# Two-pair attention of the last layer: projections two phases ahead, roots one ahead, key tiles in threes

### What is the reference?

```python
xn, ln = layernorm(context), layernorm(latents)       # the latents are the 1024 rows
q = ln @ W_q
kv = concatenate([xn @ W_kv, ln @ W_kv], axis=1)      # 77 context keys and 1024 own keys
qn = rmsnorm(q, q_gamma) * SCALE                      # over the 64 numbers of a head
kn = rmsnorm(k, k_gamma)
attn = softmax(where(mask, qn @ kn.T, -max))
out = (attn @ v) @ W_out + b_out
```

### What was edited?

`thirds` goes, and `plan64` itself places key tiles in threes for both attentions. For the one with `rms`: the projections q, k and c of phase `at + 2` come in the second half of phase `at` (those of phase 1 in the opening, where 16 filler matmuls go); the sums of squares and roots of phase `at + 1` come in the first third of phase `at`, its bf16 copies (`low`) in the last third of the first half; 2 max steps stand at the end of the first half and 16 in the second; normalising and turning of the rows of the second batch come earlier. The context's value tile moves from `V` to `Vc`, of which there are three, since it is now written two phases ahead. For the attention without `rms` the list of events stays nearly as it was.

```diff
-def thirds(phases, pairs, events, job, maxima, turn, sums, steps, waiting, ahead):
...
+def plan64(pairs, rms, ahead=()):
+
+    phases = B * pairs
     tiles = ((0, 1, 2), (3, 4, 5), (6, 7, NT))
-    first_room = (((1, 1, 1, 1), (1, 1, 1, 1), (1, 1, 1, 1)), ((2, 1, 1, 1), (2, 1, 1, 1), (2, 1, 1, 1)))
-    later_room = (((0, 0, 0, 0), (1, 1, 1, 1), (1, 1, 1, 1)), ((1, 1, 1, 0), (1, 1, 1, 1), (1, 1, 1, 0)))
-    end = (phases - 1, 1)
-    beside = {(0, 0, 0): [("norm", 2)], (0, 0, 1): [("xnorm", 2)], (0, 1, 0): [("norm", 3)], (0, 1, 1): [("xnorm", 3)],
-              (1, 0, 1): [("bias", 0)], (1, 1, 1): [("bias", 1)], (2, 0, 1): [("bias", 2)], (2, 1, 1): [("bias", 3)]}
+    if rms:
+        first_room = (((1, 1, 1, 1), (1, 1, 1, 1), (1, 0, 0, 0)), ((2, 1, 1, 1), (2, 1, 1, 1), (2, 1, 1, 2)))
+        later_room = (((0, 0, 0, 0), (0, 0, 0, 0), (0, 0, 0, 0)), ((2, 1, 1, 1), (2, 1, 1, 1), (2, 1, 1, 2)))
+        beside = {(0, 0, 0): [("xnorm", 2)], (0, 0, 1): [("norm", 3)], (0, 0, 2): [("xnorm", 3)]}
+    else:
+        first_room = (((1, 1, 1, 1), (1, 1, 1, 1), (1, 1, 1, 1)), ((2, 1, 1, 1), (2, 1, 1, 1), (2, 1, 1, 1)))
+        later_room = (((0, 0, 0, 0), (1, 1, 1, 1), (1, 1, 1, 1)), ((1, 1, 1, 0), (1, 1, 1, 1), (1, 1, 1, 0)))
+        beside = {(0, 0, 0): [("norm", 2)], (0, 0, 1): [("xnorm", 2)], (0, 1, 0): [("norm", 3)], (0, 1, 1): [("xnorm", 3)]}
+    for n in range(NC):
+        beside.setdefault((1 + n // 2, n % 2, 1), []).append(("bias", n))
     for n in range(NC - 2):
-        beside[pairs + n, 0, 0] = [("close", n)]
-        beside[pairs + n, 1, 2] = [("apply", n)]
+        beside.setdefault((pairs + n, 0, 0), []).append(("close", n))
+        beside.setdefault((pairs + n, 1, 2), []).append(("apply", n))
...
+    def scores(at, h, g):
+        *early, late = (later_room if at else first_room)[h][g]
+        for kt, n in zip(tiles[g], early):
+            maxima(n)
+            job("score", at, h, kt)
+        maxima(late)
+        others(at, h, g)
+
+    def values(at, h, g):
+        for kt in tiles[g]:
+            events.append(("value", None, at, h, kt))
+
+    def others(at, h, g):
+        for kind, *of in beside.get((at, h, g), ()):
+            events.append((kind, None, *of))
+
+    def jobs(at, *kinds):
+        if at < phases:
+            for kind in kinds:
+                job(kind, at)
 
...
+    waiting += steps(0, range(0, 4), (0, 4)) + steps(0, range(4, NT), (4, NT))
+    jobs(0, "q", "k", "c")
     if rms:
+        jobs(0, "qs", "ks", "cs")
         events.append(("root", None, 0))
-        job("v", 0)
+        jobs(0, "v")
         events.append(("low", None, 0))
-        busy(16)
-    waiting += steps(0, range(0, 4), (0, 4)) + steps(0, range(4, NT), (4, NT))
-    if rms:
+        jobs(1, "q", "k", "c")
         for t in range(NT + 1):
             busy(3 if t else 0)
             maxima(1)
+        events.append(("norm", None, 2))
     else:
         for t in range(NT):
             maxima(1)
             if t < NT - 1:
                 events.append(("early", slot, 0, t))
-        job("v", 0)
+        jobs(0, "v")
         busy(2)
         maxima(1)
-    turn(1)
-    if not rms:
-        tail = thirds(phases, pairs, events, job, maxima, turn, sums, steps, waiting, ahead)
-        assert not waiting and not ready
-        return tail
+    turn()
     for at in range(phases):
-        more = at + 1 < phases
         for h in range(2):
             last = (at, 0) if h else (at - 1, 1)
-            for g in range(5):
-                if h == 0 and g == 2 and more:
+            scores(at, h, 0)
+            if h == 0:
+                jobs(at + 1, *(("qs", "ks", "cs") if rms else ("q", "k")))
+            if last[0] >= 0:
+                values(*last, 2)
+            if h == 0 and at + 1 < phases:
+                if rms:
+                    events.append(("root", None, at + 1))
+                else:
+                    job("c", at + 1)
                     waiting += steps(at + 1, range(NT), (0, NT))
-                left, due = (caps if at else first_caps)[h][g], len(ready)
-                late = rms and h == 0 and g in (2, 3)
-                for kt in range(2 * g, min(2 * g + 2, NT + 1)):
-                    events.append(("score", slot, at, h, kt))
-                    slot += 1
-                    if not late:
-                        maxima(min(left, 1))
-                        left -= 1
-                if g == 1 and last[0] >= 0:
-                    sums(*last)
-                if rms and h == 0 and g == 2 and more:
-                    events.append(("low", None, at + 1))
-                if h == 0 and more:
-                    for kind in jobs.get((g, 0), ()):
-                        job(kind, at + 1)
-                        if g == 0 and left > 0:
-                            maxima(1)
-                            left -= 1
-                if g == 0:
-                    if last[0] >= 0:
-                        events.append(("value", None, *last, NT))
-                    if h and left > 0:
-                        maxima(min(left, 2))
-                        left -= 2
-                else:
-                    for kt in (2 * g - 2, 2 * g - 1):
-                        events.append(("value", None, at, h, kt))
-                    if left > 0 and not late:
-                        maxima(1)
-                        left -= 1
-                turn(due)
-                if h == 0 and more:
-                    if g == 1 and rms:
-                        events.append(("root", None, at + 1))
-                    for kind in jobs.get((g, 1), ()):
-                        job(kind, at + 1)
-                        if left > 0:
-                            maxima(1)
-                            left -= 1
-                if g == 3 and last[0] < 0 and late:
-                    maxima(left)
-                if g == 3 and last[0] >= 0:
-                    job("wo", *last)
-                    if last != (phases - 1, 0):
-                        close(*last)
-                    if left > 0:
-                        maxima(min(left, 2) if late else 1)
-                        left -= 2 if late else 1
-                if at == 0 and g == 4:
-                    job("xt", 2 + h)
-                if at == 0 and g == 2:
-                    events.append(("norm", None, 2 + h))
-                if g == 2 and 1 <= at <= 2:
-                    events.append(("bias", None, 2 * at - 2 + h))
-        assert not waiting and not ready
+            scores(at, h, 1)
+            if last[0] >= 0:
+                sums(*last)
+            values(at, h, 0)
+            if rms and at == h == 0:
+                job("xt", 2)
+            scores(at, h, 2)
+            if rms and h == 0 and at + 1 < phases:
+                events.append(("low", None, at + 1))
+                waiting += steps(at + 1, range(NT), (0, NT))
+            if rms and h:
+                jobs(at + 2, "q", "k")
+            values(at, h, 1)
+            turn()
+            if h == 0:
+                jobs(at + 1, "v")
+            if last[0] >= 0:
+                job("wo", *last)
+            if at == 0 and not (rms and h):
+                job("xt", 3 if rms else 2 + h)
+            for kind, *of in beside.get((at, h, "jobs"), ()):
+                job(kind, *of)
+            if rms and h:
+                jobs(at + 2, "c")
+            if rms and not h:
+                maxima(2)
+    assert not waiting and not ready
     end = (phases - 1, 1)
-    events.append(("value", None, *end, NT))
+    values(*end, 2)
     sums(*end)
-    close(phases - 1, 0)
+    events += [("close", None, NC - 2), ("apply", None, NC - 2)]
     job("wo", *end)
-    close(*end)
+    events += [("close", None, NC - 1), ("apply", None, NC - 1)]
...
-        V = [sb(f"V{i}", [P, KT, P]) for i in range(2)]
+        V = [sb(f"V{i}", [P, NT, P]) for i in range(2)]
+        Vc = [sb(f"Vc{i}", [P, P]) for i in range(3)]
         Qb, Kb = [sb(f"Qb{i}", [P, S], BF16) for i in range(2)], [sb(f"Kb{i}", [P, n_keys], BF16) for i in range(2)]
         shift = [sb(f"shift{i}", [P, S], BF16) for i in range(2)]
         ones_b, ident_b = sb("ones_b", [P, P], BF16), sb("ident_b", [P, P], BF16)
@@ -1500,7 +1435,7 @@
             root = sb("root", [P, (2 * S + CW) // 32])
             root_at = [slice(0, S // 32), slice(S // 32, 2 * S // 32), slice(2 * S // 32, (2 * S + CW) // 32)]
             rest.append((gam, rms))
-        n_rest, rows_total = 16 * len(rest), 7 + (rms is not None) + (ahead is not None)
+        n_rest, rows_total = 16 * len(rest), 8 + (rms is not None) + (ahead is not None)
 
         names = ("c_loaded ln_loaded rest_loaded mask_loaded rows_set mrow_ready gates_ready w_loaded0 w_loaded1 cx_ready "
                  "cvar_ready csize_ready var_ready size_ready pool_step xn_ready proj_done slot_done0 slot_done1 q_ready k_ready kc_ready qb_ready kb_ready kcb_ready "
@@ -1560,8 +1495,9 @@
         @block.gpsimd
         def _(pool):
```

(125 more changed lines are left out.)

### Where does the old version spend its time?

One profiled execution on the slowest core, in us unless ns is written; L12 is line 12 of the kernel. 1 busy time (PEld: TensorE's weight loads), 2 busy tenths in 40 slices (PEclk: granted clock), 3 DMA queues, 4 the chain that ended last, 5 costly groups with the idle time before them and its releaser, 6 DMA issues. The chain is left out here.

```text
span 3178.3 us, 41890 instructions
## 1 busy us (share of the span) xinstructions
PE 2899.5 (91%) x16085; PEld 1596.6 (50%) x16101; DVE 1625.7 (51%) x3316; ACT 1276.5 (40%) x1810; POOL 1285.3 (40%) x1026
## 2 busy tenths in 40 slices
PE   7999899999999999897998999968887899988898
PEld 3566444444444444343477898933333233322687
DVE  3635655555555564585651222255563777785400
ACT  4442544444444444364421111134333466565232
POOL 2241466665676666602252222215564210000443
PEclk9999999999999999998999999989998899999899
DMA  1410000000000000000035555420001000000476
GB/s 56 110 36 7 33 19 6 24 6 6 11 6 6 11 1 1 1 1 29 1 137 215 195 195 213 159 63 6 7 7 40 8 11 8 11 11 1 143 235 178
DMA packets 76857, 175.74 MB, mean 55 GB/s; under 512 B 19549, under 2 KB 54290, under 8 KB 63860
## 3 DMA queue, kind: packets, MB, share of 16 engines
q0 software_dynamic: 21744, 118.63, 10.8%
q1 hardware_dynamic: 54916, 54.43, 5.7%
HBM read 141.70 MB, written 27.64 MB: 53 GB/s over the span
## 5 line engine op out<-in xcount | busy, mean ns | idle before, releaser
L1661 POOL TENSOR_TENSOR l1x_added<-l1x_added,l1x_probs 128x1024 f32<-128x1024 f32 x224 | 527.6, 2355 | 164.3 <-ACT l1x_probs L1958 140.3
L1958 ACT ACTIVATE l1x_probs<-l1x_slots 128x1024 f32<-128x1024 f32 x256 | 262.1, 1024 | 321.9 <-PE l1x_slots L1785 320.9
L1158 DVE TENSOR_REDUCE l3a_halves<-l3a_ring 128x1 f32<-128x512 f32 x512 | 323.8, 683 | 88.4 <-PE l3a_ring L1000 84.5
L2085 DVE TENSOR_REDUCE l1x_tops<-l1x_ring 128x1 f32<-128x512 f32 x512 | 325.0, 684 | 47.9 <-PE l1x_ring L1741 47.7
L1117 ACT ACTIVATE l3a_probs<-l3a_slots 128x1024 f32<-128x1024 f32 x256 | 248.1, 1021 | 166.1 <-PE l3a_slots L1021 166.1
L1778 PE MATMUL l1x_slots<-l1x_Q,l1x_K 64*128 64x512 f32 x1152 | 301.7, 601 | 4.1 <-DVE l1x_acc L2134 1.8
L1800 PE MATMUL l1x_pv<-l1x_probs,l1x_V 128*64 128x512 f32 x1152 | 267.6, 598 | 0.0
L3752 DVE TENSOR_TENSOR l2f_hh<-l2f_sg,l2f_hid 128x256 f32<-128x256 f32 (+1 forms) x184 | 69.8, 380 | 217.3 <-ACT l2f_sg L3599 217.3
L952 POOL TENSOR_TENSOR l3a_OT<-l3a_raw,l3a_rsum 128x512 f32<-128x512 f32 x16 | 20.3, 1267 | 394.5 <-DVE l3a_rsum L1189 394.5
L3599 ACT ACTIVATE l2f_sg<-l2f_hid 128x256 f32<-128x256 f32 (+1 forms) x184 | 64.6, 352 | 280.1 <-PE l2f_hid L3515 277.8
L3515 PE MATMUL l2f_hid<-l2f_xgT,l2f_gate 128*128 128x256 f32 (+1 forms) x736 | 166.8, 349 | 2.3 <-ACT l2f_xgT L3586 1.5
(11 more groups left out here) (729 smaller groups left out, 5232.1 us busy)
## 6 DMA issues: line engine op xcount, KB each, us to landing
l1x_w<-in_l_qkv SPq DMA_DIRECT2D x16, 384.0 KB, 3.0
slots_in<-zeros SPq DMA_DIRECT2D x1, 4992.0 KB, 18.4
l2f_yg<-rows_out SPq DMA_DIRECT2D x8, 512.0 KB, 5.6
l2f_xg<-slots_in SPq DMA_DIRECT2D x15, 272.0 KB, 3.8
slots_in<-zeros SPq DMA_DIRECT2D x1, 2944.0 KB, 19.9
x<-in_x SPq DMA_DIRECT2D x4, 512.0 KB, 7.7
l1x_xn<-in_l_w SPq DMA_DIRECT2D x2, 1024.0 KB, 5.1
x<-x SPq DMA_DIRECT2D x4, 512.0 KB, 2.9
```

The source lines that it names most:

```text
L1158: nc.vector.tensor_reduce(halves[:, k % 2, col:col + 1], bank_of(banks[e]), AX.X, ALU.max).then_inc(s["bank_done"], 1)
L1661: ins = nc.gpsimd.tensor_tensor(added[h][:], added[h][:], probs[:, n % PROBS, :, :], ALU.add)
L1958: ins = nc.scalar.activation(p, s2[m % 2], ACT.Exp)
L2085: ins = nc.vector.tensor_reduce(tops[:, e * NT + t, h:h + 1], bank, AX.X, ALU.max)
```

### How fast was the old version?

| | |
|---|---|
| median of three runs | 3176.93 us (3176.88 to 3182.04) |
| profiled execution, its own time | 3180.04 us |
| its span in the profile | 3178.3 us |
| mean granted clock of TensorE | 0.972 |
| TensorE busy | 2899.5 us (91%) |
| VectorE, ScalarE, GpSimd busy | 1625.7, 1276.5, 1285.3 us |
| the last layer's attention | about 2086 to 2430 us of the span |

### Faster or slower?

Run time stayed within half a per cent, down by 0.43%.

The changed kernel takes 3165.14 us (median of six, 3160.2 to 3168.9) beside 3178.28 us for the kernel before (median of six): ratio 0.9957, 95% interval 0.9945 to 0.9968. That is faster by 13 us, 0.4%; 36 us were forecast. The profiled execution took 3168.9 us, with a span of 3167.2 us and a mean granted clock of 0.971.

What follows compares the result with a forecast made beforehand. TensorE was taken to order the work without being full, held up by the old order's waits. Phases of -12, -13, -18 and -2 us and opening +5 gave about -40, with 4 us new waits -36: 3141 us, range 3124 to 3160.

Steps and rivals of the forecast that it cites:

- the waits of the old order: Last layer's root-normalised attention: ScalarE's copies wait for roots, value bank freed late; TensorE idles 3.62 us, then 2.08 half-speed.
- the sum by phases: Last layer's attention: four phases -12, -13, -18, -2 us, opening +5; about -40, less new waits, so -36.
- the term for new waits: Last layer's root-normalised attention: some 4 us of new waits in all, turning about -40 into -36 us.
- phases of 73, 67 and 62 us: First three phases of the last layer's attention: falling from 84.9, 79.8 and 79.6 us, by 12, 13 and 18.
- a dense phase of 63.2 us: Last layer's attention: the other attention's 59.3 us a phase, with sums of squares at 3.9 us, gives 63.2 us.
- The rival: First three phases: VectorE holds up bank ring and slots 15 us a phase; 3187 us; chance of slower 0.04.
- The last phase: Last phase of the attention: near GpSimd's adding, 39.2 of 56.0 us busy, so it gives only 2 us.
- The opening: Before the first phase: takes in the second phase's projections in place of filler matmuls, +5 us.

### Why was the prediction right in its direction and wrong in its size?

The kernel became faster, by 13 us (3165.1 beside 3178.3, ratio 0.9957), not by the 36 forecast; 3165 lies above the range of 3124 to 3160.

**The main cause of the outcome.** The change takes away one set of waits and makes another of about the same length. TensorE's score tiles waited 14.5 us for PSUM slots behind ScalarE's copies and the sums of squares, and wait 2.7 us after; its maxima steps waited 10.9 us for ring banks, and wait 22.4 + 2.0 us after. All idle time between first and last score fell only from 31.0 to 27.8 us. With the maxima steps only set apart from one another, on the same engines and banks, the kernel took 3151.6 us instead of 3165.1, 13.5 us less, as much again as the change itself gained. That is the shown cause of somewhat more than half of the 24 us by which the kernel missed the forecast of 3141.

**Where the gain came from.** Between the two traces the attention became 18.9 us shorter, and only some 3 us of that is idle time. The query, key and context projections of one phase, 8.9 us of matmuls, went to the opening, which grew by only 3.5 us, since 16 filler matmuls went there. Value and output matmuls went behind the last score, where the end grew by 2.0 us. The mean value matmul fell from 638 to 599 ns, with less of them at half clock. The first of these was tested: with the projections back at a lead of one phase and the fillers back, the changed kernel took 3171.7 us, 6.5 more. The others are read from the traces and were not tested alone.

**Right: the waits of the old order.** The prediction read that ScalarE stood in the bf16 copies until the roots were done, so that the value projection's bank came free late and TensorE idled 3.62 us. With those copies alone placed later in the kernel before, the slot waits fell from 14.5 to 4.0 us and the kernel took 3172.5 us beside 3180.1. But 8.0 us of new waits stood before the maxima steps there, so even this wait was worth less than its length.

**The step that failed.** It was the sum by phases, and in it the term for new waits. The prediction had phases of 73, 67 and 62 us, built on a dense phase of 63.2 us taken over from the other attention, and "some 4 us of new waits" for all; they took 80.2, 72.0 and 65.4 us, 15.6 us over. Nearly all of that is within reach: with the maxima steps set apart they took 75.7, 67.7 and 59.7 us. So the phase lengths were sound for steps set apart, and that the change does not set them apart was overlooked. The other attention, in all phases but its first, never has two maxima steps in a row. Here 18 stand behind the bf16 copies, as they did in the kernel before; that one had at most two in a row, the changed one has four, each of two reductions at about 0.63 us, while TensorE needs 0.39 us for its part. The waits are plain in the trace of the changed kernel: 1.60, 0.81 and 0.81 us in the middle of phase 2, and again of phase 3, each time with half-clock matmuls behind them. A smaller slip lies in the lengths before: 84.9, 79.8 and 79.6 us were read from stretches that ran 2.6 to 4.8 us into the next phase and add up to nearly 5 us more than the three phases. By like boundaries the gains were 2.0, 6.8 and 13.1 us, where 12, 13 and 18 were forecast.

**The first phase.** The prediction put nothing for its maxima steps, but the changed order puts steps for the current phase while VectorE has the roots of the next: one wait of 7.53 us. With the four steps moved behind the roots the kernel took 3159.5 us, 5.7 less, and the longest wait there was 3.61 us.

**The rival.** The forecast's slower case, VectorE holding up the bank ring, named the right resource with the wrong size: 15 us a phase were supposed, and all bank waits together grew by 13.5 us. Its reason, the amount of VectorE's work, carries only part of them: with the same work and the steps set apart, 13.4 us of the 24.4 were left. It was carried as an alternative with a small chance where it should have been a term of the sum, since the order of steps in the diff already showed four in a row.

**The last phase and the end.** Forecast -2 us, measured -2.5 in the phase and +2.0 behind it: with threes, more value tiles and an output projection stand behind the last score. The reason given, that GpSimd's adding is near to bounding this phase, did not hold: TensorE is busy 38.16 of 38.49 us there, so that a number so near was luck. The opening grew by 3.5 us where +5 was forecast.

**What stays open.** With the maxima steps set apart and the four of the first phase moved as well, the kernel took 3149.5 us beside 3181.8 of the kernel before, a gain of 32.3 us where 36 were forecast. The two traces show 18.9 us for the change and the medians 13 us. Single executions differ by a part of this: the kernel before, traced twice, differed by 3.4 us in this attention and by 2.9 us in the last block. The rest was not looked into.

The Trainium skill, page "Perfetto Trace Analysis", section "Optimization Strategy", says of consistent bubbles that the same gap repeating "can mean there isn't enough SBUF/PSUM for the next tile to be allocated". The trace shows such a gap, a bank wait that repeats to 0.01 us. But with three banks as before, the bank waits fell from 22.4 to 12.7 us when the order alone was changed, so here the places of the steps were the cause of that part; the count of banks was not tried.

### What carries over to other kernels?

When links of a dependency chain are pulled apart, ask what each wait had kept apart: here the score tiles no longer waited behind ScalarE's copies, but four maxima steps came to stand in a row where there had been at most two. Ask also what a moved piece of work replaces: projections that took the place of fillers cost 3.5 us instead of 8.9. A ring of few banks needs its producer steps set between other matmuls, at about the consumer's pace, and no step should be issued while the consumer's queue holds a long chain for another purpose. Taking a neighbour's dense time as a bound is sound only if the neighbour's spacing can be taken over too.

### What did the runs show of the hardware?

The clock behind the same wait differed from one execution to the next. In phase 2 of the kernel before the 3.62 us wait is followed by four score matmuls in 2.08 us, at a granted clock of 0.50; in the second trace of the same program the same wait is followed by this:

```profile
2246.50 1.13 PE L1778 MATMUL l3x_slots<-l3x_Q,l3x_K 64*128 64x512 f32 x4 [3.62 <-ACT l3x_V L1921]
...
2247.86 3.50 PE L1800 MATMUL l3x_pv<-l3x_probs,l3x_V 128*64 128x512 f32 x8
```

The granted clock is 1.00 under the score matmuls and 0.54 under the value matmuls (eight of these take 1.94 us before the wait). Between the two traces, with idle times of 31.0 and 30.9 us, the attention differs by 3.4 us. The Trainium skill, page "TensorE: Matmul & The Clock Gate", section "What's actually happening", says that the throttled state is the default and activity releases it. The rows agree in that 1.2 GHz follows a pause in work, in one trace at once and in the other after about 1 us of matmuls.

VectorE's multiplication of two SBUF tiles took very different times with and without GpSimd at work. View of that line, kernel after (ns min/median/max):

```profile
L2011 DVE SCALAR_TENSOR_TENSOR l3x_K<-l3x_raw_in,l3x_gam,l3x_sq x8: 300/2090/2111, 2116.5 to 2306.7; 128x1024 f32<-128x1024 f32 x4, 128x77 f32<-128x77 f32 x4
```

And the timeline in phase 3, where GpSimd adds without a break from 2299.76 to 2308.72:

```profile
2299.76 8.96 POOL L1597 TENSOR_TENSOR l3x_added<-l3x_added,l3x_probs 128x1024 f32<-128x1024 f32 x3 [4.29 <-ACT l3x_probs L1895]
...
2306.43 0.27 DVE L2009 STREAM_TRANSPOSE l3x_sq<-l3x_root 128x96 f32<-128x96 f32 x1
2306.73 2.09 DVE L2011 SCALAR_TENSOR_TENSOR l3x_K<-l3x_raw_in,l3x_gam,l3x_sq 128x77 f32<-128x77 f32 x1
```

The 77-column product took 0.30 us in phase 1, at 2152.22, when GpSimd's addition had ended (at 2147.69 + 3.22 = 2150.91), and 2.09 us here, ending at 2308.82 when the addition ends; the transpose with one SBUF input right before it was not held up. The Trainium skill, page "SBUF — State Buffer", section "SBUF: two separate sides", says that a VectorE operation with two SBUF inputs and a GpSimd operation that reads SBUF take a shared pair of ports as an exclusive lock. The rows agree with that; no run isolated it.
